# Another order of work in two mixture layers: who norms two blocks, when blocks are scored, and when zeros are stored

**Profile.** One profiled execution on the slowest core, in us unless ns is written; L12 is line 12 of the kernel. 1 busy time (PEld: TensorE's weight loads), 2 busy tenths in 40 slices (PEclk: granted clock), 3 DMA queues, 4 the chain that ended last, 5 costly groups with the idle time before them and its releaser, 6 DMA issues. The chain is left out here.

```text
span 1056.6 us, 17608 instructions
## 1 busy us (share of the span) xinstructions
PE 933.2 (88%) x5414; PEld 581.2 (55%) x5432; DVE 698.0 (66%) x2510; ACT 550.1 (52%) x1066; POOL 381.8 (36%) x464
## 2 busy tenths in 40 slices
PE   6999699998999799989998998946986999994886
PEld 4756566655566467656756666532443565652442
DVE  4688433327887578864797423177886899964885
ACT  6722133334666866659322333235885555445893
POOL 3105768740000122322007788613211465531110
PEclk9999799998999999999899999976997999996998
DMA  9868988965442362114427888769900000000112
GB/s 321 320 226 294 180 193 211 215 130 191 135 158 75 140 230 105 74 49 144 180 66 154 170 239 199 112 217 233 204 0 1 1 1 0 0 1 1 42 40 80
DMA packets 77738, 140.74 MB, mean 133 GB/s; under 512 B 16433, under 2 KB 47521, under 8 KB 75553
## 3 DMA queue, kind: packets, MB, share of 16 engines
q1 hardware_dynamic: 60576, 111.28, 30.4%
q0 software_dynamic: 17088, 28.58, 17.3%
HBM read 82.17 MB, written 58.72 MB: 133 GB/s over the span
## 5 line engine op out<-in xcount | busy, mean ns | idle before, releaser
L740 POOL DMA_INDIRECT ffn_sums<-ffn0a_xT,ffn0a_into x40 | 62.5, 1562 | 19.9 <-issue 9.8
L740 POOL DMA_INDIRECT ffn_sums<-ffn0b_xT,ffn0b_into x40 | 62.7, 1567 | 14.2 <-issue 10.4
L2366 PE MATMUL main_ps_k<-dense_first_xb,main_w 128*128 128x512 bf16 x112 | 36.6, 398 | 19.4 <-ACT ffn1a_silu L2301 9.6
L2791 PE MATMUL main_ps_k<-mixing_first_xk,mixing_wk 128*128 128x512 f32 (+1 forms) x96 | 47.0, 613 | 4.2 <-POOL main_opened_mark L2008 4.2
L1196 DVE TENSOR_TENSOR ffn0a_h<-ffn0a_sg,ffn0a_ps_b 128x160 f32<-128x160 f32 x32 | 10.3, 321 | 54.0 <-ACT ffn0a_sg L1031 53.9
L1196 DVE TENSOR_TENSOR ffn0b_h<-ffn0b_sg,ffn0b_ps_b 128x160 f32<-128x160 f32 x32 | 10.3, 321 | 53.1 <-ACT ffn0b_sg L1031 53.0
L2796 PE MATMUL attn_ps_r<-mixing_first_xr,mixing_wr 128*128 128x512 f32 (+1 forms) x96 | 45.3, 594 | 0.0
L2806 PE MATMUL attn_ps_y<-mixing_wv,attn_out 128*128 128x256 f32 (+1 forms) x192 | 43.0, 379 | 1.2 <-ACT attn_yn L2748 1.2
L1822 DVE COPY_PREDICATED main_spare<-attn_attend_causal,attn_attend_ps_a 128x1024 f32<-128x1024 int32 x32 | 39.8, 1297 | 5.9 <-issue 5.9
L891 PE MATMUL ffn0b_ps_b<-main_x,ffn0b_h 128*32 128x256 f32 (+2 forms) x144 | 43.5, 403 | 0.0
L891 PE MATMUL ffn0a_ps_b<-main_x,ffn0a_h 128*32 128x256 f32 (+2 forms) x144 | 43.5, 403 | 0.0
(11 more groups left out here) (500 smaller groups left out, 2619.0 us busy)
## 6 DMA issues: line engine op xcount, KB each, us to landing
main_x<-w_experts SPq DMA_DIRECT2D x16, 1536.0 KB, 6.9
main_spare<-ffn_sums SPq DMA_DIRECT2D x20, 1024.0 KB, 5.5
ffn_sums<-main_lent SPq DMA_DIRECT2D x36, 512.0 KB, 6.0
ffn_sums<-main_x SPq DMA_DIRECT2D x28, 512.0 KB, 3.7
main_x<-ffn_sums POOLq DMA_DIRECT2D x12, 512.0 KB, 7.1
ffn_rows<-ffn0a_early SPq DMA_DIRECT2D x8, 512.0 KB, 9.3
main_spare<-ffn_sums SPq DMA_DIRECT2D x8, 512.0 KB, 4.6
ffn_rows<-ffn0b_early SPq DMA_DIRECT2D x8, 512.0 KB, 3.1
```

Of the source, the lines that this page charges most:

```text
L740: g.indirect_dma_start(out=sums[:, :], out_offset=IndirectOffsetOnAxis(ap=into[:, at, j:j + 1], axis=0), in_=ys[:, n % NY, :], in_offset=N ...
L2366: ins = mm(ps[:], wt[:, k, m * P:(m + 1) * P], xb[:, p, k, :], start=k == 0, stop=k == KD - 1)
L2791: ins = mm(ps_k[0:rows, m % 2], wk[:, k, at:at + rows], xk[:, p, k, :], start=k == 0, stop=k == KD - 1)
```

**Old kernel.**

| what | value |
|---|---|
| time, median of 3 runs | 1056.75 us (1055.28 to 1057.07) |
| profiled execution: its own time | 1058.43 us |
| profiled execution: its span | 1056.6 us |
| TensorE matmul busy | 933.2 us (88%) |
| VectorE busy | 698.0 us (66%) |
| ScalarE busy | 550.1 us (52%) |
| GpSimd busy | 381.8 us (36%) |
| TensorE's mean granted clock | 0.953 |

**Computes.**

```python
def _L0_ffn_ref(hidden_states, ...):            # the mixture layer, run twice
    topk_idx, topk_w = _router(x, router_w, e_bias)   # 32 experts in 8 groups, 3 groups, then 4 experts
    dest = e_sorted * C + jnp.where(valid, pos, 0)    # C = 160 slots of each expert
    Xp = x[slots_token].reshape(E, C, d)
    G = jnp.einsum('ecd,edi->eci', Xp, W_gate)
    U = jnp.einsum('ecd,edi->eci', Xp, W_up)
    Y = jnp.einsum('eci,eid->ecd', jax.nn.silu(G) * U, W_down)
    Yf = Y.reshape(EC, d) * slots_w[:, None]
    out = jnp.zeros((T, d), x.dtype).at[slots_token].add(Yf)
    shared = jax.nn.silu(x @ shared_gate.T) * (x @ shared_up.T) @ shared_down.T
    return (out + shared).reshape(b, s, d)

x = x + 0.5 * _L0_ffn_ref(_layernorm(x), ...)   # the first mixture layer
x = x + _L0_attn_ref(_layernorm(x), ...)
x = x + 0.5 * _L0_ffn_ref(_layernorm(x), ...)   # the second mixture layer, same weights
x = x + 0.5 * _L1_ffn_ref(_layernorm(x), ...)
x = x + _L1_attn_ref(_layernorm(x), ...)
x = x + 0.5 * _L1_ffn_ref(_layernorm(x), ...)
```

**Patch.** It acts on both mixture layers. VectorE applies the norm of blocks 6 and 7, with a semaphore of their own. TensorE transposes and scores blocks 4 to 7 with only one half-block of the shared network between, and the rest of the shared work follows; counting and number_slots move ahead by one piece of shared work each. ScalarE and VectorE follow that order: VectorE's hidden moves back against the choice and the tables. SyncE stores the weights of the choice ahead of the second shared output; in ffn0a the last four zero-fills of one scratch table go behind the fourth shared output, directly ahead of the first two loads of expert weights.

```diff
--- before.py
+++ after.py
@@ -484,6 +484,7 @@
     with Scope(nc, name) as sc:
         LW = 4
         NY = 9
+        BY_DVE = NB - 2
         NP = NM * NPG
         ps_a = sc.psum("ps_a", [P, 2, 512])
         ps_b = sc.psum("ps_b", [P, 4, 512])
@@ -544,6 +545,7 @@
         into = sc.sb("into", [P, NM, NPG], I32)
         scale = sc.sb("scale", [P, NM, NPG])
 
+        xn_late_ready = sc.sem("xn_late_ready")
         router_landed = sc.sem("router_landed")
         shared_landed = sc.sem("shared_landed")
         bias_landed = sc.sem("bias_landed")
@@ -594,6 +596,10 @@
             return (xT_front[:, :, n * BN:(n + 1) * BN] if n < NF
                     else xT_late[:, :, (n - NF) * BN:(n - NF + 1) * BN])
 
+        def normed(b):
+
+            return (ln.xn_ready, b + 1) if b < BY_DVE else (xn_late_ready, b - BY_DVE + 1)
+
         def finished(e):
 
             return (CAP * (e + 1)) // P
@@ -630,7 +636,7 @@
                         .then_inc(x_stored[min(b // 2, 1)], 16)
 
                 def rows(b):
-                    sp.wait_ge(ln.xn_ready, b + 1)
+                    sp.wait_ge(*normed(b))
                     sp.dma_start(by_tile[:, b * BT:(b + 1) * BT, 0:D], ln.xn[:, b]).then_inc(ln.xn_stored[b % 2], 16)
 
                 def weights(r):
@@ -671,9 +677,9 @@
                     arriving[4]()
                 rows(6)
                 start_sums(6)
-                shared(0)
                 rows(7)
                 start_sums(7)
+                shared(0)
                 if ahead:
                     sp.wait_ge(ahead.x_stored, 16 * len(ahead.blocks))
                     sp.wait_ge(x_stored[1], 32)
@@ -681,17 +687,18 @@
                     load(1)
                 else:
                     clear(sp, cleared[0], range(4, NB), zero, zero_stored)
+                weights(0)
+                weights(1)
                 shared(1)
                 if not ahead:
                     clear(sp, cleared[1], range(4), zero, zero_stored)
-                weights(0)
-                weights(1)
                 shared(2)
                 if not ahead:
-                    clear(sp, cleared[1], range(4, NB), zero, zero_stored)
                     clear(sp, other, LATE, zero, zero_stored)
                     sp.wait_ge(x_stored[1], 16 * (NB - 2))
                 shared(3)
+                if not ahead:
+                    clear(sp, cleared[1], range(4, NB), zero, zero_stored)
                 if not ahead:
                     load(0)
                     load(1)
@@ -771,7 +778,7 @@
                 mm = nc.tensor.matmul
 
                 def turn(b):
-                    pe.wait_ge(ln.xn_ready, b + 1)
+                    pe.wait_ge(*normed(b))
                     after(pe, ln.xT_ready, b)
                     for k in range(KD):
                         for t in range(BT):
@@ -908,42 +915,42 @@
                 up(0, 1)
                 turn(3)
                 router(2)
-                up(1, 0)
                 router(3)
                 turn(4)
-                up(1, 1)
+                up(1, 0)
                 turn(5)
                 router(4)
-                pe.wait_ge(halved, 1)
-                down(0, 0)
                 turn(6)
                 router(5)
-                down(0, 1)
                 turn(7)
                 router(6)
                 router(7)
+                up(1, 1)
+                pe.wait_ge(halved, 1)
+                down(0, 0)
+                down(0, 1)
                 up(2, 0)
                 pe.wait_ge(constants_set, 1)
                 count(0)
                 up(2, 1)
+                count(1)
                 down(1, 0)
                 down(1, 1)
                 up(3, 0)
-                count(1)
                 down(2, 0)
+                number_slots(0)
                 up(3, 1)
                 down(2, 1)
                 up(4, 0)
-                number_slots(0)
                 down(3, 0)
+                number_slots(1)
                 up(4, 1)
                 down(3, 1)
-                number_slots(1)
                 up(5, 0)
                 down(4, 0)
+                number_slots(2)
                 up(5, 1)
                 down(4, 1)
-                number_slots(2)
                 down(5, 0)
                 down(5, 1)
                 number_slots(3)
@@ -1053,23 +1060,21 @@
                 turned(2)
                 apply(5)
                 gate(0, 1)
-                apply(6)
                 turned(3)
                 act.wait_ge(shared_landed, 48)
                 s.activation(wd[:], wd[:], ACT.Copy, scale=0.5).then_inc(halved, 1)
-                apply(7)
-                gate(1, 0)
                 s.preload_act_table_set(EXP_AND_LN)
                 scores(0)
                 turned(4)
+                gate(1, 0)
+                turned(5)
+                turned(6)
+                turned(7)
+                s.preload_act_table_set(EXP_AND_LN)
+                scores(1)
                 gate(1, 1)
-                turned(5)
                 keep(0, 0)
-                turned(6)
                 keep(0, 1)
-                s.preload_act_table_set(EXP_AND_LN)
-                turned(7)
-                scores(1)
                 gate(2, 0)
                 gate(2, 1)
                 keep(1, 0)
@@ -1116,6 +1121,14 @@
                     after(dve, shift_ready, b - 1)
                     ln.dve_moments(number(b), lambda t: b * BT + t)
 
+                def apply(b):
+                    p = b % 2
+                    dve.wait_ge(ln.rstd_ready, b + 1)
+                    for t in range(BT):
+                        ins = v.tensor_scalar(ln.xn[:, b, t, :], x[:, b * BT + t, :], ln.moments[:, p, t, 0:1],
+                                              ln.rstd[:, p, t:t + 1], ALU.subtract, ALU.mult)
+                    ins.then_inc(xn_late_ready, 1)
+
                 def hidden(n, m, ps=None):
                     dve.wait_ge(gate_made, 2 * n + m + 1)
                     after(dve, y_made, 2 * (n - 1))
@@ -1238,42 +1251,44 @@
                 moments(6)
                 moments(7)
                 hidden(0, 1)
+                apply(6)
+                apply(7)
                 index.dve_start()
-                hidden(1, 0)
                 dve.wait_ge(bias_landed, 16)
                 score_groups(0)
                 choose_groups(0)
-                hidden(1, 1)
+                hidden(1, 0)
                 choose_experts(0)
                 score_groups(1)
-                hidden(2, 0)
+                hidden(1, 1)
                 choose_groups(1)
-                hidden(2, 1)
                 count_first_half()
                 choose_experts(1)
+                hidden(2, 0)
                 split_slots(0)
                 weigh(0)
-                hidden(3, 0)
+                hidden(2, 1)
                 split_slots(1)
                 row, tile_a, tile_b = range(SB), range(SB, SB + SA // 2), range(SB + SA // 2, SB + SA)
                 index.dve_planes(0, row)
                 weigh(1)
                 index.dve_planes(0, tile_a)
-                hidden(3, 1)
+                hidden(3, 0)
                 index.dve_planes(0, tile_b)
                 index.dve_planes(1, row)
                 index.dve_tokens(0, ps_d)
-                hidden(4, 0)
+                hidden(3, 1)
                 index.dve_planes(1, tile_a)
                 index.dve_planes(1, tile_b)
-                hidden(4, 1)
+                hidden(4, 0)
                 index.dve_planes(2, row)
                 index.dve_tokens(1, ps_d)
+                hidden(4, 1)
                 index.dve_planes(2, tile_a)
                 hidden(5, 0)
                 index.dve_planes(2, tile_b)
+                index.dve_planes(3, row)
                 hidden(5, 1)
-                index.dve_planes(3, row)
                 index.dve_tokens(2, ps_d)
                 index.dve_planes(3, tile_a)
                 index.dve_planes(3, tile_b)
```

**Predicted.** In the first mixture layer TensorE waits for gathers and its clock falls; the second is bound by TensorE. Gains of 6.3 us (3.1 plus 3.2) and 1.5 us total 7.8 us, giving 1049 us, between 1043 and 1056.

**After the run.** Slower: a run takes 1.1% more time than it did.

The changed kernel takes 1069.23 us (median of 4 runs, 1067.57 to 1071.62), the kernel before 1056.91 us beside it (4 runs): a ratio of 1.0108, with a 95% interval of 1.0077 to 1.0140. It is slower. The traced execution has a span of 1068.1 us against 1056.6, 11.5 more.

What follows compares the result with a forecast made beforehand.

Steps and rivals of the forecast that it cites:

- The second scores 7 us and the slot tables 6.5 us earlier: First mixture layer: the new order brings the second half's scores 7 us and the slot tables 6.5 us earlier.
- The first gathers, with fewer fills beside them, landed between 100 and 110: First mixture layer: gathers start near 82.5, meet less zero-fill traffic and land near 100 to 110.
- TensorE at the row transposes (the turning of the gathered rows) by 115.7, no longer waiting for gathers: First mixture layer: TensorE reaches the row transposes near 115.7 instead of 118.85.
- 6.3 us won in the first layer: First mixture layer's sum: 3.1 us from earlier row transposes and 3.2 us because TensorE's clock stays up.
- the term for the clock: First mixture layer, first row transpose to first expert_down: 3.2 us won because TensorE's clock stays up.
- The strongest way to slower, 1062 us with 3 us lost in each layer: Late zero-fills delay the first expert weights while VectorE and TensorE wait for each other: 1062 us; slower had chance 0.08.
- The second layer, 1.5 us won in the tail: Second mixture layer, TensorE-bound, about 0; earlier gathers shorten the tail into the scatter-adds, 0 to 3 us, say 1.5.

**Why the prediction was wrong.**

The forecast was 1049 us, faster; measured were 1069.23 us against 1056.91, 1.08% slower (interval 0.77% to 1.40%), outside the range of 1043 to 1056.

**Main cause.** In the first mixture layer SyncE's queue lands late. Behind the fourth output of the shared network (fourth shared store) stand 2 MB of zero-fills, the first experts' weights and the last two shared stores, and all of it passes while GpSimd's gathers run. Before the change these fills were issued from 82.36 on, ahead of the first gather at 89.28, and the weights and stores had no fills ahead of them. TensorE stands 15.46 us at its first matmuls with experts' weights (expert_up), as these loads landed a median of 34.2 us after their issue, against 14.0 us before the change. GpSimd's first scatter-add, which adds the first expert output in memory, waits besides for all fills and shared stores. Output and last shared store were both there at 143.3; it starts 12.4 us late (144.34 against 131.94), and the layer's last scatter-add 12.3 us late.

Both parts of the change are needed for the full loss. With the fills alone moved in the old kernel the time rose by 0.28% (0.06% to 0.49%); with the new order of the engines but the fills in their old place, it rose by 0.47% (0.20% to 0.75%). With the gathers' second group held back, the loads landed in 14.6 us, fills ahead of them and all. With the four fills stored before any gather, the changed kernel took 1052.16 us, 0.68% (0.39% to 0.96%) below the kernel before.

**The second scores 7 us and the slot tables 6.5 us earlier: nearly right.** They came 6.0 and 5.9 us earlier, and the gathers began at 83.34 (82.5 forecast, 89.28 before).

**The first gathers, with fewer fills beside them, landed between 100 and 110: right.** The tenth was issued at 95.53 and landed 11.8 us later, at 107.3.

**TensorE at the row transposes (the turning of the gathered rows) by 115.7, no longer waiting for gathers: right, 1.3 us too early.** It was there at 116.96, and the idle of 5.82 us was gone.

**6.3 us won in the first layer: the step that failed.** The sum ended at the gathers and at TensorE. It took the fills as traffic that the gathers would be spared, and did not set down when the first weights would land, though they stand behind those fills, nor when the last shared store would, for which the first scatter-add waits. Both landings belonged in the sum. In the kernel before, the loads had landed 14.0 us after their issue; in the changed one they took 34.2 us.

The issue of the loads is moved by what is ahead (from 94.21 to 103.74), and the time to land is not that of the old trace, since beside running gathers SyncE's queue passed about one packet for each of theirs. This shows best where its queue was never empty: with the new order and the fills in their old place, from 98 to 122 us in pieces of 4 us, the gathers passed 106, 101, 120, 100, 101 and 95 packets and SyncE's queue 113, 101, 124, 102, 105 and 99. From 94 to 121 us it passed 658 packets before the change and 670 after, with 678 and 711 of the gathers, but 4.50 MB before and 3.31 MB after, as fills came in place of loads. The Trainium skill, in "DMA: Bandwidth & Descriptors", section "Queues, rings and completion order", says that each DMA engine alternates between the queues it has work for, a packet at a time; these nearly equal counts agree with it. One stretch does not: from 98 to 102 us of the changed kernel, after SyncE's queue had moved nothing for 4 us, it passed 15 packets against 126 of the gathers, though a shared store and fills had been issued from 97.72 on; why stays open.

The 6.3 us exist at TensorE, but they end where the scatter-adds wait. With the loads put ahead of the fills, the first matmuls behind an expert's hidden layer (expert_down) came at 122.71 instead of 128.89, 6.2 us earlier, yet the last shared store landed at 139.2, the first scatter-add came 8.3 us late, and the next sublayer's first matmul 5.8 us late; the time was 0.47% above the kernel before. With the fills stored early, the first expert_down came at 125.12, 3.8 us earlier. There the term for the clock came out: 6.73 us passed from the first row transpose to the first expert_down, against 10.04 before (3.2 won forecast), at a clock of 1.00 in the stretch from 119 to 130 us, where it had been 0.60. The row transposes came only 0.5 us earlier, in an execution that was already 1.8 us late against the changed kernel's at TensorE's first matmuls for the slot tables (80.69 and 78.91). At the next sublayer's first matmul 1.8 us were left (240.81 against 242.59), and at the first transposes behind the second mixture layer 2.5 us (697.68 against 700.18). This was the longest execution of its six, so its trace doesn't show where the rest of the 0.68% came from.

**The strongest way to slower, 1062 us with 3 us lost in each layer: part of the cause, at a quarter of its size, given too small a chance.** It named the late fills ahead of the weights, but neither the gathers that slow the queue nor the shared stores behind; with the fills put back the kernel was still 0.47% slower. The loss was 12.1 us at the first layer's first expert_down (140.98 against 128.89) and none in the second, where no fills are moved. It was given a chance of 0.08, and no landing time of the weights stood behind that.

**The second layer, 1.5 us won in the tail: right.** There the fills are stored ahead of the layer. TensorE's first transposes of the layer were 14.06 us late (487.37 against 473.31), its row transposes 15.26 us (590.65 against 575.39), and the next layer's first transposes 12.05 us (712.23 against 700.18). So the layer gave back 2.0 us: 1.2 lost before the experts, 3.2 won behind, with the scatter-adds 9.8 us behind the row transposes instead of 17.8. The other traces agree: from its first transposes to the next layer's this layer took 226.9 to 227.7 us in three traces with the old order and 224.9 to 226.6 us in four with the new one.

**What stays open.** In the kernel before, 1.1 MB less beside the first ten gathers left them at 29.3 us to the first row transpose (29.6 with it), where the new order, with 2.4 MB beside them, had them landed after 24.0 us; what sets their time is not settled beyond that.

**What to carry to other kernels.**

When a change starts one kind of transfer earlier, list every transfer that still has to land while it runs, with the instruction that waits for each, and give each a new landing time: the old time from issue to landing does not carry over. Work that can be done long before anybody waits for it, such as zero-fills, goes into stretches in which the slow transfers don't run; moved from under the gathers to before them, 2 MB of fills turned the same new order from 1.08% slower to 0.68% faster. Removing one wait by exchanging neighbours in a queue only handed it to the next consumer here: with the loads put first, the scatter-adds waited for the fills and the shared stores behind them, and the kernel was still 0.47% slower than before. A gain counts only where it reaches the end of the stage: there TensorE was 6.2 us earlier, and the next sublayer began 5.8 us later.

**What the runs showed of the hardware.**

Gathers of rows held the DMA engines at 107 GB/s with a share of 0.96 (96 to 102 us of the changed kernel), while SyncE's fills and loads without them moved 427 GB/s at 1.01. A busy share of the DMA engines thus says little about the bytes that could still pass. And the slowing went both ways in these runs. The loads of 1.5 MB, with the same fills ahead of them, took a median of 14.6 us to land with the second group of gathers held back and 34.2 us beside it. The first group of gathers, in the same order of work, took 27.7 us with 3.87 MB of SyncE's queue beside it and 22.7 us with 2.38 MB.
